# Moving the jobs that stand beside the attention heads to other steps

### Which function is being tuned?

```python
# x: (8, 512, 512), ctx: (8, 77, 512); 16 heads
x = x + self_attention(layernorm(x))         # latent = x @ basis.T; scores = latent @ M_h @ latent.T, causal softmax, @ v, @ o_w.T + o_b
x = x + cross_attention(layernorm(x), ctx)   # q from x, k and v from ctx, softmax over 77 positions, @ Wo.T + bo
x = x + moe_ffn(layernorm(x))                # shared SwiGLU expert and the top 2 of 8 routed experts
```

### What was edited?

It gives nearly all jobs of the table other steps, and with them the additions, the layer-norm stages, the request for the next context and the stores of the residual. No operation is added, removed or resized. The context's jobs, yT, o, the left factor of the next batch's head 0 and x2T go to lower steps; x1T (layer norm 1's transposes) and xo (the final projection) with layer norm 3's stages go to higher ones.

```diff
--- before.py
+++ after.py
@@ -51,26 +51,26 @@
 
 
 REST_STEPS = {
-    "ctxT": (2,),
-    "k": (4,),
-    "cv": (6,),
-    "yT": (8, 8, 9, 9),
-    "o": (11, 11, 12, 12),
-    "x2T": (16, 17, 17, 18),
-    "q": (20, 21, 22, 23),
-    "cs": (23, 23, 24, 25, 26, 27, 29, 30, 33, 33, 35, 35, 39, 39, 40, 41),
-    "cpT": (27, 28, 29, 30, 32, 32, 34, 35, 38, 38, 40, 42, 44, 44, 45, 46),
-    "cy": (29, 32, 34, 37, 40, 43, 46, 49),
-    "y2T": (51, 52, 52, 52),
-    "xo": (54, 54, 55, 55),
+    "ctxT": (0,),
+    "k": (2,),
+    "cv": (3,),
+    "yT": (6, 6, 7, 8),
+    "o": (10, 10, 11, 12),
+    "x2T": (15, 15, 16, 16),
+    "q": (20, 20, 21, 22),
+    "cs": (23, 23, 24, 25, 26, 26, 29, 30, 31, 31, 35, 36, 39, 39, 40, 41),
+    "cpT": (28, 28, 30, 30, 32, 32, 34, 38, 38, 38, 42, 42, 43, 44, 45, 46),
+    "cy": (29, 32, 36, 39, 42, 43, 46, 49),
+    "y2T": (51, 51, 52, 52),
+    "xo": (55, 56, 56, 57),
     "x3T": (60, 60, 61, 61),
     "logits": (63,)}
 
 AHEAD_STEPS = {
-    "x1T": (13, 14, 15, 19),
-    "latent": (24,),
-    "v": (28, 36, 42, 48),
-    "left": (61,)}
+    "x1T": (19, 19, 21, 21),
+    "latent": (22,),
+    "v": (28, 37, 44, 49),
+    "left": (60,)}
 
 
 def by_step(steps_of):
@@ -79,10 +79,10 @@
 
 REST, AHEAD_JOBS = by_step(REST_STEPS), by_step(AHEAD_STEPS)
 START_JOBS = [("x1T", c) for c in range(KT)] + [("latent", 0), ("v", 0), ("left", 0), ("v", 1), ("v", 2), ("v", 3)]
-K_LOW_STEP, XN2_STEP, XN3_STEP = 6, 14, 57
-CONTEXT_STEP, LOADS_STEP, X2_STORE_STEP, XN_STORE_STEP = 25, 1, 57, 60
-RES_BIAS_STEPS, X1_BIAS_STEPS, NORMALISE_STEPS = (6, 7, 8, 9), (19, 20, 21, 22), (10, 11, 11, 12)
-LN2_SCALE_STEP, LN3_SCALE_STEP, LN1_SCALE_STEP = 13, 56, 10
+K_LOW_STEP, XN2_STEP, XN3_STEP = 4, 14, 59
+CONTEXT_STEP, LOADS_STEP, X2_STORE_STEP, XN_STORE_STEP = 32, 1, 59, 60
+RES_BIAS_STEPS, X1_BIAS_STEPS, NORMALISE_STEPS = (4, 6, 8, 9), (18, 20, 21, 22), (9, 10, 12, 13)
+LN2_SCALE_STEP, LN3_SCALE_STEP, LN1_SCALE_STEP = 13, 57, 9
 LN1_STEPS = (4, 5, 8, 9)
```

### What does the profiler show before the change?

The page is one execution under the profiler, slowest core; times in us unless marked ns, Lnnn a source line. Parts: engine busy times, 40 slices in busy tenths (PEclk is TensorE's granted clock), DMA queues, the critical chain, the costliest instruction groups (busy, mean ns, idle before and its releaser), DMA issues. The chain is left out here.

```text
span 2512.0 us, 47811 instructions
## 1 busy us (share of the span) xinstructions
PE 2065.9 (82%) x15882; PEld 1161.3 (46%) x15883; DVE 1200.7 (48%) x2462; ACT 1039.3 (41%) x2024; POOL 961.7 (38%) x964
## 2 busy tenths in 40 slices
PE   4578878868878788778776753999999989999997
PEld 2344544544544445545444441444444445555553
DVE  4446756656656567567565444223222233333332
ACT  3655655656655556556565222211111122222221
POOL 3754343343343352343343105755500114444442
PEclk9778989989989889899898876999999989999999
DMA  5462453463453543633536018234311124455453
GB/s 185 77 120 56 73 142 53 72 140 62 96 111 63 120 91 63 149 59 72 129 69 137 2 59 149 52 119 131 103 50 50 50 96 83 86 85 90 84 88 60
DMA packets 425583, 224.43 MB, mean 89 GB/s; under 512 B 373688, under 2 KB 373688, under 8 KB 423328
## 3 DMA queue, kind: packets, MB, share of 16 engines
q1 hardware_dynamic: 385440, 128.16, 25.7%
q0 software_dynamic: 21712, 51.46, 10.3%
q10 hardware_dynamic: 18224, 42.16, 5.1%
HBM read 84.98 MB, written 52.83 MB: 55 GB/s over the span
## 5 line engine op out<-in xcount | busy, mean ns | idle before, releaser
L453 POOL TENSOR_TENSOR probs<-probs 128x128 f16<-128x128 f32 (+3 forms) x512 | 403.6, 791 | 711.2 <-ACT probs L553 711.0
L551 ACT ACTIVATE probs<-score_bank,neg_max 128x128 f32<-128x128 f32 (+3 forms) x512 | 269.6, 527 | 203.4 <-DVE neg_max L725 181.9
L725 DVE TENSOR_REDUCE neg_max<-score_bank 128x1 f32<-128x128 f32 (+3 forms) x512 | 242.8, 479 | 80.7 <-PE score_bank L895 77.7
L553 ACT ACTIVATE probs<-score_bank,neg_max 128x128 f16<-128x128 f32 (+3 forms) x512 | 270.7, 529 | 0.0
L1327 PE MATMUL ffn_bank<-experts,w 128*128 128x512 f16 x512 | 194.9, 381 | 34.3 <-PEq L1052 34.3
L1571 PE MATMUL ffn_bank<-experts,w 128*128 x576 | 219.5, 381 | 4.2 <-DVE w L1510 2.6
L1572 PE MATMUL ffn_bank<-experts,w 128*128 x576 | 219.5, 381 | 0.0
L1573 PE MATMUL ffn_bank<-experts,w 128*128 x576 | 219.5, 381 | 0.0
L893 PE MATMUL score_bank<-latents,left 128*128 128x128 f16 (+3 forms) x512 | 165.1, 323 | 59.8 <-DVE left L283 45.2
L907 PE MATMUL y_bank<-values_of,probsT 128*128 128x33 f16 x1280 | 156.3, 184 | 70.3 <-DMA probsT<-probs 61.2
L1448 POOL DMA_INDIRECT out<-w,rows x72 | 113.5, 1577 | 246.1 <-DVE w L1526 207.4
(11 more groups left out here) (276 smaller groups left out, 5205.4 us busy)
## 6 DMA issues: line engine op xcount, KB each, us to landing
experts<-in_ew POOLq DMA_DIRECT2D x13, 1024.0 KB, 5.9
probsT<-probs SPq DMA_TRANSPOSE x512, 2.8
x_res<-in_x ACTq DMA_DIRECT2D x8, 1024.0 KB, 9.6
x<-x_res ACTq DMA_DIRECT2D x8, 1024.0 KB, 4.4
xn<-xn ACTq DMA_DIRECT2D x8, 1024.0 KB, 5.1
xn_transposed<-xT ACTq DMA_DIRECT2D x8, 1024.0 KB, 5.4
experts<-xn_transposed SPq DMA_DIRECT2D x8, 1024.0 KB, 4.9
experts<-x SPq DMA_DIRECT2D x8, 1024.0 KB, 5.7
```

The lines of the kernel that those rows point to most:

```text
L453: nc.gpsimd.tensor_tensor(low_of(probs16, j), probs_of(j), high_of(probs16, j), ALU.subtract).then_inc(probs_low, 1)
L551: nc.scalar.activation(probs_of(k).rearrange("p n t -> p (n t)"), src, ACT.Exp, bias=bias, scale=1.0).then_inc(exp_done, 1)
L553: nc.scalar.activation(high_of(probs16, k).rearrange("p n t -> p (n t)"), src, ACT.Exp, bias=bias, scale=1.0).then_inc(exp_done, 1)
L725: nc.vector.tensor_reduce(neg_max[:, k % STEPS:k % STEPS + 1], score_bank[k % BANKS][:, 0:n], AX_X, ALU.max, negate=True).then_inc(max_don ...
```

### How fast was the old version?

| what | value |
|---|---|
| median of 3 runs | 2518.64 us (2513.01 to 2520.37) |
| the profiled execution | 2513.82 us, span 2512.0 us |
| PE busy | 2065.9 us (82%) |
| DVE busy | 1200.7 us (48%) |
| ACT busy | 1039.3 us (41%) |
| POOL busy | 961.7 us (38%) |
| instructions | 47811 |

### What happened to the run time?

New time over old: 0.9547, so faster.

The changed kernel takes 2401.9 us (median of 4 runs, 2401.06 to 2404.39) against 2515.85 us beside it; the ratio is 0.9547, 95% interval 0.9528 to 0.9566. The profiled execution after took 2402.69 us, span 2400.9 us.

A forecast was written before the change was run, and what follows sets the result against it. The prediction took TensorE, with holes, to bound the attention turns, and summed 2518.6 - 20 (start) + 23 (layer norm 2) + 7 (yT's wait) - 7 (wider spacing) to about 2521 us; it predicted 2520 us, range 2494 to 2544.

The forecast's parts named there:

- the start: Turn's start: context values, moved from step 6 to 3, run in the wait for the transposed probabilities; 20 us off.
- layer norm 2: Three x1T jobs, 3.3 us a turn, leave TensorE's wait there for steps 19 to 21, where it has work; 23 us on.
- layer norm 3: Near the turn's end: its hole only moves by two steps, and about 6 us a turn stay.
- the work to be the same before and after: All attention turns: TensorE's work does not change, so only its holes can, seven times in seven full turns.
- about as much back: Wider spacing of k, cv, yT and o returns about what yT's new wait costs; 7 us off.
- The new wait of yT for the last head: Step 6: TensorE waits while VectorE writes the last head's output; estimated 1 us a turn, 7 us on.
- The way to the other side: Steps 0 to 12: even spacing closes the start's 6.6 us hole, about 2495 us; faster by over 0.3% had chance 0.34.

### Why was the prediction wrong?

The forecast was 2520 us, no clear difference, with 2494 to 2544 us as the range; 2401.9 us lies far below.

**The main cause.** The attention part runs in turns, one for each batch entry, of 64 steps (scores of 16 heads by 4 query tiles), and beside the steps stand jobs: the output projection (yT, its transposes, and o), the cross-attention (q, cs, cpT, cy), its projection (xo), the transposes behind each layer norm (x1T, x2T, x3T), the values v, the left factors (one of the two factors of each head's scores) and others. The turns are bound by TensorE, which carries out all this in a fixed order, so every job that is not ready stops everything behind it. The new steps change what stands ahead of a job's input on the engines that make it, so that more jobs find their input or their bank ready. TensorE waits 28.1 us instead of 37.1 us in a turn, and 18.0 instead of 27.8 us of its busy time run at the granted clock of 0.50; 9.1 and about half of 9.8 us make 14.0 of the 15.2 us that a turn is shorter (175.6 to 160.5). The gain is spread over the turn: with only the cross-attention's jobs and the values moved the kernel was 50 us faster, with only the context's jobs, yT and o moved 38 us, with only x1T, the latents, x2T and the queries 34 us, with only the final projection and layer norm 3 moved 19 us; the whole change brought 114 us, less than the 141 us of the sum, as two parts can save the same time at half clock only once. Two of the waits are traced to their cause, that of o for yT and that of a score for head 15's left factor, both told below; for the cross-attention it is shown that the move brings the gain, not through which of its steps.

**The step that failed most: the middle of the turn was left out of the sum.** The forecast priced the start, layer norm 2 and layer norm 3, and nothing of cs, cpT and cy, the 40 cross-attention jobs. That stretch showed no large hole, yet in steps 28 to 43, with waits of at most 1.7 us, TensorE's idle time comes to 8.6 us a turn, and 4.4 us of its busy time there run at half clock. Moving these jobs with v was worth 50 us and took 2.2 us of the idle and 3.3 us of the half-clock time off; moving v alone brought nothing that can be told (ratio 1.002, 0.9999 to 1.0041). So cs, cpT and cy are needed for the largest of the four gains. The transposes cpT no longer wait for the exponential (12.7 us in six turns before), and their wait for a free bank grew from 8.7 to 17.0 us.

**The clock was not priced at all.** The forecast took the work to be the same before and after, so only idle time could change. TensorE's busy time fell by 6.1 us a turn. With x1T, the latents, x2T and the queries moved, idle time did not change (37.1 and 37.0 us a turn) and the kernel still became 34 us faster; the trace shows its busy time at half clock at 18.4 instead of 27.8 us a turn. The Trainium skill, in "TensorE: Matmul & The Clock Gate", section "A second HAM failure mode: psum-queue depth-cycling", says that in a kernel measured there, frequent short idle pieces between groups of products made the clock go up and down and cost throughput. The trace agrees: before the change the clock halved for 3.4 us in the middle of the cross-attention, between a wait of 1.2 us and one of 1.1 us. Why it halves there, and stays up at the same place of the turn with x1T, the latents, x2T and the queries moved, where waits of 1.2 and 1.7 us follow each other, stays open: no run here separates it from where in time the waits fall.

**Layer norm 2: wrong sign. The term was mis-sized, and the gain behind it is mostly the clock.** The forecast charged three moved jobs x1T of 1.1 us each, which had filled TensorE's wait for layer norm 2, 23 us in all. With x1T and the latents alone moved the kernel was 20 us faster: idle time 36.4 instead of 37.1 us a turn, busy time at half clock 23.7 instead of 27.8. The size was four transposes of 0.273 us, but the four of one job overlap. The timeline of the kernel before has two such jobs in steps 13 and 14:

```profile
385.81 0.61 PE L799 MATMUL job_bank<-ident,x_in 128*128 128x128 f32 x4
...
387.37 0.61 PE L799 MATMUL job_bank<-ident,x_in 128*128 128x128 f32 x4
```

All four together take 0.61 us. Step 14 took 0.90 us with the job and 0.46 us without it, so a job costs 0.45 us, not 1.1. TensorE's extra wait for layer norm 2 came to 0.6 us a turn with that move alone, not 3.3. With x2T and q moved as well it rose from 2.7 to 4.7 us in the whole change, but other waits went away, such as the 1.6 us of the first cross-attention scores for the queries.

**The start: right in sign, wrong in mechanism.** The forecast gave 20 us to the context values running in the shadow of the probabilities' DMA. With the context's jobs, yT and o moved the gain was 38 us, but the wait for the transposed probabilities fell by only 0.7 us a turn (26.8 to 22.6 us in six turns) where the forecast had 2.8, and steps 0 to 7 became longer (19.7 to 23.4 us, and 22.9 in the whole change). The gain came in steps 8 to 12, 22.4 to 14.5 us, where the output projection no longer waits for yT and runs at full clock. The forecast had booked this spacing as "about as much back" as the new wait, 7 us. It is not the spacing either: two steps lie between the last yT and the first o before and after. Before, VectorE made the second half of the last two yT behind layer norm 1's reciprocal deviation and negated mean, two operations on 128x4 numbers that took 1.27 and 0.71 us beside GpSimd's operations of 1.26 and 0.67 us, and TensorE waited up to 3.2 us. Now the last yT goes ahead of them, they take 0.25 and 0.15 us, and TensorE waits at most 0.6 us.

**The new wait of yT for the last head: right, but mis-sized.** The forecast put it at 1 us a turn; it is 20.6 / 6 = 3.4 us.

**Layer norm 3: wrong.** The forecast let its hole of 6 us only move. Before, the left factor of head 15 and the four normalisations both had step 57, it stood behind them on ScalarE, and step 60's score waited 5.9 us for it. Now it has step 58 and they have step 59, so it goes ahead of them; the score waits 1.8 us and x3T 3.3 us. That is 0.8 us a turn less. With the end of the turn moved alone, which gave 19 us, idle time fell by 2.3 us a turn (37.1 to 34.9); another 1.2 us of it is the shorter wait for the transposed probabilities at the turn's start, and the rest is not traced.

**The way to the other side** named in the forecast was that the even spacing of the wide jobs closes the start's hole, 2495 us. The start's hole did not close: in the turn that the forecast went by, the first 14 us still have 4.4 us without work on TensorE (6.6 before), and over six turns the idle time of steps 0 to 7 grew from 5.6 to 7.1 us a turn.

### What carries over to other kernels?

In a pipeline whose busiest engine works in a fixed order, add up the short waits of a whole period, not only the visible holes: here the jobs of a stretch whose waits were at most 1.7 us brought 50 us, the most of the four parts. Ask of each wait what stands ahead of its input on the engine that makes it: one step less took the last yT from behind 1.9 us of other work on VectorE. Price a job by what its step costs with and without it, since the durations of pipelined products overlap (a job of four transposes cost 0.45 us, not 1.1). Count TensorE's busy time at half clock beside its idle time; a new order can change it in stretches that it does not touch.

### What did the runs show of the hardware?

- The same products took 138.5 us a turn in one order and 133.2 us in another with the same idle time, 37.1 and 37.0 us; busy time at the granted clock of 0.50 was 27.8 and 18.4 us.
- The granted clock was 0.50 in a stretch in which TensorE was busy 3.38 of 3.40 us; the one ahead of it, busy 3.38 of 4.70 us with one wait of 1.2 us, had 1.00. In another kernel it stayed at 1.00 through waits of 1.2, 1.7 and 0.3 us in 12 us.
- VectorE's operation on 128x4 numbers (`rstd<-moments`) took 0.17 us by the median, but 0.88 to 1.29 us in each of six turns before, where a GpSimd operation of 1.26 us ran beside it, and ended within 0.03 us of that operation's end each time.
- Reckoned at full clock, a turn's products took 123.4 to 124.7 us in all the kernels of this study, so idle time and half-clock time together account for the differences between them to 1.3 us a turn.
